# Delta rule on four quadrants: earlier block inverses, other order of waits and of VectorE's steps

**Trace summary.** One profiled execution on the slowest core, in us unless ns is written; L12 is line 12 of the kernel. 1 busy time (PEld: TensorE's weight loads), 2 busy tenths in 40 slices (PEclk: granted clock), 3 DMA queues, 4 the chain that ended last, 5 costly groups with the idle time before them and its releaser, 6 DMA issues. The chain is left out here.

```text
span 3362.3 us, 116571 instructions
## 1 busy us (share of the span) xinstructions
PE 2413.8 (72%) x42871; PEld 1887.1 (56%) x42871; DVE 1780.6 (53%) x4534; ACT 1283.9 (38%) x4539; POOL 1494.9 (44%) x1527
## 2 busy tenths in 40 slices
PE   4833777777777778777777777777622279889997
PEld 3312666666666666566666666666511258855554
DVE  5632456555555555565555555566565646633333
ACT  2732344434434344343444344344312136522222
POOL 0108666556566566566666566566500025500000
PEclk7965799999899999999999999999956689989999
DMA  1373333333334243334334334322300000000000
GB/s 47 142 217 65 54 77 57 54 62 70 48 64 72 51 66 66 49 69 63 58 61 67 52 63 73 45 58 39 35 2 0 3 11 0 1 29 10 19 19 12
DMA packets 565622, 172.52 MB, mean 51 GB/s; under 512 B 479392, under 2 KB 540480, under 8 KB 564544
## 3 DMA queue, kind: packets, MB, share of 16 engines
q1 hardware_dynamic: 425664, 156.43, 22.7%
q10 hardware_dynamic: 139392, 8.67, 3.5%
HBM read 107.83 MB, written 57.15 MB: 49 GB/s over the span
## 5 line engine op out<-in xcount | busy, mean ns | idle before, releaser
L1191 POOL TENSOR_TENSOR t<-qk,tab 128x512 f32<-128x512 f32 x544 | 679.0, 1269 | 7.8 <-DMA qk<-qk_d 7.8
L1198 POOL TENSOR_TENSOR kq<-t 128x512 f32<-128x512 f32 x272 | 344.7, 1267 | 276.9 <-PE pair L973 257.4
L1210 POOL TENSOR_TENSOR qg<-kq,dq 128x256 f32<-128x256 f32 x271 | 196.7, 726 | 506.4 <-ACT dq L1121 365.1
L1108 ACT ACTIVATE u<-bank,modew 128x64 f32<-128x64 f32 x1024 | 237.3, 314 | 454.9 <-DVE u L1264 384.1
L927 PE MATMUL bank<-s,qt 64*64 64x64 f32 x8224 | 357.9, 222 | 72.5 <-issue 49.2
L927 PEld LDWEIGHTS bank<-s,qt 64*64 64x64 f32 x8224 | 305.8, 137 | 101.6 <-issue 100.0
L1259 DVE TENSOR_TENSOR ma<-pair,dk 128x512 f32<-128x512 f32 x271 | 187.3, 691 | 299.2 <-PE pair L973 299.2
L1093 ACT ACTIVATE kt<-pair 128x256 f32<-128x256 f32 x256 | 98.1, 383 | 617.3 <-DVE bank L1244 546.1
L927 PE MATMUL bank<-dd,ma 64*64 64x64 f32 x4128 | 193.7, 236 | 166.5 <-DMA dd<-d_img 121.6
L1118 ACT ACTIVATE dk<-bank,lnb 128x64 f32<-128x64 f32 x1088 | 254.9, 331 | 116.6 <-issue 58.8
L1253 DVE TENSOR_TENSOR qt<-bank,const 128x256 f32<-128x256 f32 x258 | 109.2, 423 | 328.2 <-PE bank L927 328.2
(11 more groups left out here) (378 smaller groups left out, 5276.3 us busy)
## 6 DMA issues: line engine op xcount, KB each, us to landing
d_img<-xblk SPq DMA_DIRECT2D x33, 512.0 KB, 2.6
tab<-tab_d SPq DMA_DIRECT2D x128, 128.0 KB, 3.3
qk<-qk_d SPq DMA_DIRECT2D x128, 128.0 KB, 2.8
qk<-qk_d SPq DMA_DIRECT2D x256, 64.0 KB, 2.3
dd<-d_img SPq DMA_DIRECT2D x396, 32.0 KB, 3.5
tab_d<-proj_tab SPq DMA_DIRECT2D x32, 384.0 KB, 6.5
mblk<-m_img SPq DMA_DIRECT2D x33, 256.0 KB, 2.7
qk_d<-proj_qn SPq DMA_DIRECT2D x32, 256.0 KB, 2.0
```

Source lines behind the costliest of these rows:

```text
L1108: last = A(u[:, i, :], w_p[:, i * C:(i + 1) * C], ACT.Copy, scale=s.modew[:, bass.ds(head, 1), i:i + 1].rearrange("p o u -> p (o u)"))
L1191: last = TTT(dst[:, :, :, :], qk[:, :, part, t].unsqueeze(2).broadcast_to([P, 2, U, C]), tab[:, part, :, t].unsqueeze(1).broadcast_to([P, ...
L1198: TTT(kq[:, slot:q + 1:q - slot, :, :], t1[:, :, :, :], t2[:, :, :, :], ALU.add).then_inc(rotd, 1)
L1210: TTT(qg[:, slot, :, :], kq[:, RING + slot % 2, :, :], dq[:, :, :], ALU.mult).then_inc(qgd, 1)
```

**Starting point.**

| | before |
|---|---|
| time, median of 3 | 3345.54 us |
| profiled execution | 3364.18 us, span 3362.3 us |
| PE (TensorE matmul) busy | 2413.8 us, 72% |
| DVE (VectorE) busy | 1780.6 us, 53% |
| ACT (ScalarE) busy | 1283.9 us, 38% |
| POOL (GpSimd) busy | 1494.9 us, 44% |
| `dd` from `d_img` products, first and last start | 349.6 and 2428.2 us |

**Task.**

```python
def step(S, inp):
    q_t, k_t, v_t, b_g, b_beta = inp
    S = S * jnp.exp(b_g)[..., None, None]
    kv = jnp.einsum('mbhk,mbhkv->mbhv', k_t, S)
    dv = (v_t[None] - kv) * b_beta[..., None]
    S = S + k_t[..., :, None] * dv[..., None, :]
    o_t = jnp.einsum('mbhk,mbhkv->mbhv', q_t, S)
    return (S, o_t)

S0 = jnp.zeros((M, B, H, DK, DV), jnp.float32)      # M=8, B=4, H=8, DK=DV=64
_, ys = jax.lax.scan(step, S0, (qt, kt, vt, gt, bt)) # 512 tokens
o = jnp.einsum('tmbhv,hm->bthv', ys, mode_w)
```

**Change tried.** Five edits in the delta stage. `turn_qt` waits until the product before has been read (`qtd`) and no longer for the inverse (`invd`). GpSimd writes the next keys and queries once the gram before the last is done. The substitution is spread over iterations 1 to 4 in place of 1 to 5, and `turn_x` and `fetch_d` come one iteration sooner. VectorE's first columns of an iteration now stand behind the first Horner sum and ahead of the masked gram; the next columns stand behind state and inverse.

```diff
             def turn_qt(h, group, slot):
                 if slot % CB in (0, CB // 2):
                     pe.wait_ge(d_in[slot % CB // (CB // 2)], group * D_IN + D_IN)
-                stood(invd, h)
+                stood(qtd, h)
                 product(qt_p, ma[:, slot, :, 0, :], dd[:, slot % CB, :, 1, :]).then_inc(qtp, 1)
...
-                if (back or g == -1) and c == 6:
+                if (back or g == -1) and c == 5:
                     fetch_d(g + 1, not back)
                 if (back or g == -1) and c == 0:
                     send_m(g + 1, not back, 1 - par)
                 if back or g == -1:
                     if c == 0:
                         fresh_x(g + 1)
-                    if c == 5:
+                    if c == 4:
                         turn_x(g + 1)
                 decays(n + LAG + 1)
...
                 pool.wait_ge(rot2, e + 1)
-                before(pool, gramd, e)
+                before(pool, gramd, e - 1)
                 before(pool, ksp, e - RING + 1)
...
-            SUB = {1: (0, 0, 1, 3), 2: (3, 4, 5, 6), 3: (6, 7, 8, 9), 4: (9, 10, 11, 12), 5: (12, 15, 15, 15)}
+            SUB = {1: (0, 0, 2, 3), 2: (3, 4, 6, 7), 3: (7, 8, 10, 11), 4: (11, 12, 14, 15)}
...
                 if back or first_h:
                     added(s1p, h, s1, hslot, s1d)
+                if subs and c in SUB:
+                    substitute(g + 1, *SUB[c][0:2])
                 if back or e >= 0:
                     early_ma(e, (slot + LAG) % RING, n)
                 if back and c < CB - 1:
                     back_u2(n)
                 if back or first_h:
                     added(s2p, h, s2, hslot, s2d)
-                if subs and c in SUB:
-                    substitute(g + 1, *SUB[c][0:2])
                 if back and c < CB - 1:
                     back_st(g, c)
+                if back or first_h:
+                    added(s3p, h, inv[(c + 1) % 2], hslot, invd)
                 if subs and c in SUB:
                     substitute(g + 1, *SUB[c][1:3])
-                if back or first_h:
-                    added(s3p, h, inv[(c + 1) % 2], hslot, invd)
```

**After the run.** The edit saved 4.7% of the run time.

The changed kernel takes 3190.74 us (median of 4 runs, 3181.16 to 3200.19) against 3346.78 us for the kernel before beside it: a ratio of 0.9526, 95% interval 0.9489 to 0.9563, or 156 us less. The forecast was 3227 us.

The account below looks back on a forecast made before the run. What TensorE's in-order products wait for was taken to set the delta stage's pace. 4.7 + 1.0 - 2.0 = 3.7 us a group, times 32, took 118 us off 3345.5: 3227 us, range 3160 to 3295 us.

Parts of the forecast that it names:

- Sooner blocks: Step 6 of each group: blocks sent a step, some 5 us, earlier remove the whole 3.7 us wait and 1.0 us lower clock.
- ScalarE's new wait: End of step 4: ScalarE waits for the last column, so copies and decays come late; costs 2.0 us a group.
- The wait for the inverse: TensorE's turned product: dropping its wait for the inverse gives back at most 32.2 us, 1.0 us a group.
- State ahead of the columns: VectorE's new order, state before columns: counted within the at most 1.0 us a group of the dropped inverse wait.
- k and q a gram sooner: GpSimd's 245.0 us wait before writing k and q is off the path; dropping it gives nothing.
- The lower clock: Step after the block wait, at granted clock 0.68, takes 7.8 us against about 7; goes with the wait, 1.0 us a group.
- strongest way to slower: ScalarE's wait, 2.5 us and more a group, lowers the clock and blocks still come late: about 3375 us; slower 0.05.

**Why the prediction was right, and where one step was wrong.**

The main cause of the 156 us is two waits of TensorE's in-order list that went. First, the 16-row block inverses came back from memory too late in step 6 of each group (a step is one of the eight iterations of a group). Second, in each step the turned product (`turn_qt`) waited for the inverse of the chunk before, with the state's product behind it in the list. Neither does it alone: sending the blocks sooner and nothing else gave 46 us (3308.75 us), dropping the wait for the inverse and nothing else gave 76 us (3288.04 us), and both together, with the columns at their old places and the wait for k and q dropped too, gave 166 us (3188.31 against 3354.47 us). Together they give more than the sum of 122 us: spreading the substitution over four steps in place of five puts a second column ahead of the inverse, and that costs only as long as TensorE waits for the inverse (with the sooner blocks alone it stood idle for it for 63.4 us, against 32.9 before).

**Sooner blocks.** The prediction had the whole DMA wait of 3.7 us go, and with it 1.0 us of lower clock, 4.7 us a group. Measured: step 6 went from 10.83 to 6.96 us and step 7 from 7.16 to 6.48, 4.55 us together; 0.2 us of that wait is left in the trace. This step was right, though what it calls two DMA bounces is one store and one load.

**ScalarE's new wait.** The prediction put 2.0 us a group against the gain, because ScalarE stands until the last column and its decays come late. The changed trace has TensorE idle there for 73.6 us in all, and with the two copies moved behind k's copy step 5 fell from 8.80 to 6.83 us, 1.97 us. The size was right, but it is made of two parts: in groups where the clock stayed up step 5 took 8.31 us, 1.48 us more than 6.83, and the other 0.49 us came in the groups in which the clock fell, for which the term had nothing. That this can't be had for nothing is what the prediction did not see: with the copies later, ScalarE waits for the store instead and step 6 takes 10.33 us; the kernel is then 54 us slower by the medians, 38 us by the ratios.

**The wait for the inverse.** The prediction said that dropping it gives back at most its own 32.2 us, 1.0 us a group, with the new order of VectorE's steps counted in. This is the step that failed: dropped alone it gave 76 us. TensorE's idle time for the inverse was only a part of the price. The other part stands in TensorE's rows as idle time for which the profile names nothing ("issue"). Summed over the 256 steps, from TensorE's idle times of more than 0.15 us in one trace of each kernel:

| kernel | its wait for the inverse | idle for the inverse | idle, "issue" |
|---|---|---|---|
| before | kept | 32.9 us | 185.3 us |
| sooner blocks alone | kept | 63.4 us | 184.2 us |
| changed, this wait put back | kept | 0 | 174.8 us |
| before, this wait dropped alone | dropped | 0 | 146.9 us |
| changed | dropped | 0 | 140.0 us |
| changed, k and q wait put back | dropped | 0 | 148.0 us |
| changed, columns at their old places | dropped | 0 | 143.2 us |
| changed, block copies behind k's copy | dropped | 0 | 149.6 us |

Dropped alone, it took 32.9 us of the one and 38.4 us of the other, and the 256 steps became 72.2 us shorter; TensorE's idle time for all else did not become less. Put back into the changed kernel, it made no idle time for the inverse, but 34.8 us more of the other, and the kernel was 29 us slower by the ratios. So the price is shown, and in which rows it stands; why a wait brings more of these gaps stays open.

An explanation by a round trip was at hand: state, a column and inverse on VectorE, then the turned product and only behind it the state's product on TensorE, while VectorE is idle until the turned product comes. It explains the idle time for the inverse, but not the rest. VectorE's idle time before `qt`, 328.2 us over the whole trace before and 77.2 after, is for the greater part another matter: it fell to 182.5 us with the sooner blocks alone, and to 274.1 us with the wait dropped alone.

The term of 1.0 us a group measured 2.3 by itself (64.67 to 62.41 us a group). In the whole change it is what is left: steps 0 to 4 gave 2.05 us, and step 5 without ScalarE's wait gave 0.63 (7.46 to 6.83). So 4.55 + 2.68 - 1.97 = 5.26 us a group, where 4.7 + 1.0 - 2.0 = 3.7 was forecast. The missing 1.7 us were small enough to leave the time inside the range.

**State ahead of the columns.** It has no value of its own: with the columns at their old places and all else of the change kept, the time is 3188.31 against 3190.74 us. It has one only while the wait is there. With the wait for the inverse kept, the new order took 3223.26 us and the old one 3308.75 us; the latter also kept the wait for k and q. The new order takes away TensorE's idle time for the inverse, 63.4 us, and the dropped wait takes that away too, and the gaps besides.

**k and q a gram sooner.** The prediction gave it nothing, though GpSimd had waited 245.0 us. With that wait put back the kernel took 3194.94 us, and the intervals overlap. Right, for the changed kernel; it was not tried by itself in the kernel before.

**The lower clock.** The windows around the DMA wait before, then stretches of two groups after, show it (columns as in the windows ahead: stretch, us, PE, PEld, DVE, ACT and POOL busy, granted clock, DMA share, GB/s):

```profile
1255.20:1258.40 3.20, 0.13 (x6) 0.02 (x1) 0.00 (x0) 1.03 (x5) 2.04 (x3) 0.86 1.22 63
1258.40:1263.00 4.60, 4.59 (x72) 4.17 (x74) 1.61 (x4) 0.38 (x1) 1.13 (x1) 0.50 0.39 32
```

```profile
1278.90:1281.10 2.20, 0.19 (x7) 0.05 (x2) 0.80 (x3) 2.20 (x9) 0.16 (x1) 1.00 0.11 43
1281.10:1286.40 5.30, 4.92 (x136) 4.38 (x136) 2.56 (x6) 1.85 (x8) 4.86 (x5) 1.00 0.54 115
1342.20:1344.20 2.00, 0.02 (x1) 0.00 (x0) 0.67 (x2) 2.00 (x9) 0.13 (x1) 1.00 0.13 49
1344.30:1349.00 4.70, 4.70 (x94) 4.45 (x95) 2.03 (x5) 1.79 (x8) 4.54 (x5) 0.64 0.52 118
```

Before, 3.2 us with almost no product were followed by 4.6 us at a granted clock of 0.50, the lower level of 1.2 GHz. After, the 2.2 us of waiting for ScalarE were followed by 5.3 us at 1.00 in one group, but 2.0 us of the same wait by 4.7 us at 0.64 in the next. Over the 32 groups the mean granted clock rose to 1.00 in steps 6 and 7 (0.87 and 0.77 before) and fell from 1.00 to 0.91 in step 5. Step 5 had a lower clock in 15 groups and took 9.36 us there, against 8.31 us in the other 17. So the prediction's strongest way to slower, in which ScalarE's wait lowers the clock as the old one did, came about in half of the groups: 1.05 us in each of the 15, 16 us in all. Its other half, blocks that still come late, did not. The Trainium skill, on the page "TensorE: Matmul & The Clock Gate", section "HAM oscillation — how this bites in real kernels", tells of a kernel in which each tile waits for a DMA and then starts at the lower level; the trace before agrees, with 0.50 behind the wait.

**What to carry to other kernels.**

The idle time that ends at a wait need not be its whole price. Here it was 32.9 us of 76, and in the changed kernel none of 29. So drop the wait alone and measure, and sum all idle time of the engine before and after, with that for which the profile names nothing. A wait for a reused buffer should ask for the last reader of that buffer and not for a later result that happens to imply it. When two edits mend the same wait, try each alone in the kernel before and undo each alone in the changed one, since the price of one depends on the other. And count a lower clock over all groups: one group showed none.

**What was not expected of the hardware.**

The length of one idle stretch did not decide the clock. In the changed kernel TensorE stood idle for 2.06 us before the mask product of step 5 in 24 of the 32 groups; in 12 of them it went on at 1.00 through the step, and in 12 the clock fell. A shorter idle stretch was followed by one at 0.67:

```profile
1267.20:1268.70 1.50, 0.01 (x2) 0.00 (x0) 0.42 (x1) 1.50 (x8) 0.28 (x1) 1.00 0.01 2
1268.70:1273.90 5.20, 5.16 (x102) 4.71 (x104) 4.00 (x13) 1.31 (x6) 3.61 (x4) 0.67 0.43 118
```

It was one of the gaps that the profile puts down to nothing; such gaps cut through rows of like products too. Here is one inside a single state update of the kernel before, TensorE's timeline:

```profile
1221.49 0.45 PE L1030 MATMUL pair<-u,kt 64*64 64x64 f32 x15 [0.27 <-DVE u L1264]
1223.64 0.21 PE L1030 MATMUL pair<-u,kt 64*64 64x64 f32 x1 [1.69 <-issue]
```

They stand at regular places of the list: in the kernel before, 107 of the 123 distances between two such gaps of over 0.6 us are whole multiples of about 121.5 matmuls. What makes them was not tried and stays open. They are there in all kernels, but not alike: over the 256 steps they make 175 to 185 us where the turned product waits for the inverse and 140 to 150 us where it does not, so some 40 us of the difference stand in them.
